# Moving the last stage's first block into the last unit of attention, on one core

## The chip, the cores and the metric

The kernel runs on one core of one Trainium2 chip. Its time is the device time in microseconds (us) of one launch, median of several runs. TensorE is PE in the profile (its weight loads are PEld), VectorE is DVE, ScalarE is ACT, GpSimd is POOL, and SyncE, which here issues every DMA, is SP. SPq, DVEq and PEq are the instruction queues (sequencers) of those engines.

## What is computed

Two transformer-like layers over x of shape [4, 2048, 256], all in 32-bit floats:

```python
xn = layernorm(x)
x  = x + attention(xn) + gated_ffn(xn)        # 16 heads of 16 channels, softmax over 2048 keys
xn = layernorm(x)
x  = x + recurrence(xn) + tanh_ffn(xn)        # per-token softmax over 8 heads, decayed scan over tokens
```

## The kernel before

The kernel has three stages, and between them all five engines meet at a barrier, `end_phase`: each drains its queue, raises the semaphore `phase_done` and waits until all five have.

**Stage 1** makes normalised x, queries, keys, values and the gated feed-forward. Queries, keys and x with the feed-forward added go to DRAM scratch (`scratch_q`, `scratch_k`, `scratch_x`); the values stay on chip in `v_all`.

**Stage 2** is attention: 64 units numbered 0 to 63, each two heads by 1024 queries. A unit has 16 key tiles `kt`. For each tile PE makes four score blocks (`scores`, [128 keys, 512 queries], in three PSUM banks in turn), ACT takes the exponential of each (`exponentials`, into `probs`), and PE multiplies the exponentials by the values (`weigh`, called through `burst`, three bursts for two tiles, two tiles late). Beside that PE makes scores once more for the units ahead, and DVE takes their row maxima (`max_scores`, `maxima`; four more PSUM banks). Values carry a column of ones, so the output of a unit has 16 rows of sums of values and one row of softmax sums for each head. When a unit is done, at `kt == 2` of the next one, ACT copies its output from PSUM (`copy_output`, tile `o_head`), and SP stores it to `scratch_o` (`store_output`). Unit 63 has no units ahead of it: PE and DVE do no maxima in it. After the loops ACT copies and SP stores unit 63's own output.

**Stage 3** is everything after attention, in 16 blocks of 512 tokens (`c` counts them, four to a batch). The softmax sums of all heads are read from `scratch_o` into `recip`, DVE inverts them, they go to `scratch_r`, and from there each block reads its share, spread over the channels, into `a_sum`. For one block POOL multiplies (`attention_normal`: `a_raw` by `a_sum`), ACT rounds to the high part (`attention_hi`), POOL makes the low part (`attention_lo`), PE projects with 24 matmuls of 256 columns (`project_out`), DVE adds the residual and takes the moments (`residual`) and inverse roots (`roots`), ACT normalises (`residual_normal`), PE transposes (`xn_transposes2`), ACT and DVE split that into high and low parts (`evacuate_t2`, `norm_lo`). Then `step` does the rest of the block, from the 24 q matmuls on, with the projection of the next block inside it. Before the first `step` all of this stands by itself for block 0. Batch 3's last two heads, whose sums come last, are inverted apart (`last_sums`).

Each engine runs its queue in order: what stands behind a waiting instruction waits as well. The order between engines is set by semaphores written out by hand. SP, after the last unit:

```python
sp.wait_ge(recip_ready, 1)                       # line 503
...
store_output(LOOP, 3)
sp.wait_ge(o_stored[0], 64 * (NU // 3 + 1) + OPEN_DMA)
end_phase(sp, 2)
```

## Time and profile before

| what | us |
|---|---|
| median of 3 runs | 3603.99 (3597.79 to 3604.12) |
| the profiled execution, time | 3594.74 |
| the same, span of the profile | 3592.9 |
| stage 2's last matmul ends, from the span's start | 2963.8 |
| stage 3's first q matmul starts | 3006.32 |

The span is what the profile covers of one execution; that execution's time is 1.84 us more. Over the span PE is busy 3428.8 us (95%), DVE 3282.3 (91%), ACT 2628.0 (73%) and POOL 676.0 (19%), but these shares are averages over stages with different limits. The profile also has, for each stretch, the clock that TensorE was granted: 1.00 is 2.4 GHz, 0.50 is 1.2 GHz. Busy columns come in the order PE, PEld, DVE, ACT, POOL, with the number of instructions in brackets.

### The profile page before, as it was taken

The page shows a single profiled execution, that of the slowest core. Times are in us where ns is not written, and L with a number is a line of the kernel's source. Part 1 is how long each engine was busy: PE and PEld are TensorE (multiplying, and loading weights), DVE is VectorE, ACT ScalarE, POOL GpSimd, SP SyncE. Part 2 cuts the span into 40 slices and gives each one's busy share as a digit, 9 for nine tenths or more (in the row PEclk, how much of TensorE's full clock was granted, in tenths as well). Part 3 has the DMA queues.
Part 4 walks back from the last instruction along what each step waited for, and adds up shares of the span by engine and source line. Part 5 has one row for each costly group of instructions (what it writes and reads, how often), then busy time and mean ns, then how long its engine had stood idle before and what let it go on. Part 6 is the DMA issues. An engine that isn't in the chain of part 4 may idle for free.

```text
span 3592.9 us, 81867 instructions
## 1 busy us (share of the span) xinstructions
PE 3428.8 (95%) x29136; PEld 1792.7 (50%) x29136; DVE 3282.3 (91%) x6289; ACT 2628.0 (73%) x4874; POOL 676.0 (19%) x383
## 2 busy tenths in 40 slices
PE   7999799999999999999999999999999995999996
PEld 5666444444444444444444444444444444878785
DVE  8999699999999999999999999999999953788785
ACT  2333268888888888888888888888888883555653
POOL 6888500000000000000000000000000002455554
PEclk9999789999999999999999999999999997999998
DMA  4444501211111211111121111112111102122110
GB/s 143 140 132 126 140 3 23 39 26 23 24 25 23 33 32 24 23 24 23 24 40 25 24 23 25 23 25 40 24 23 24 23 14 75 43 65 70 49 59 24
DMA packets 91916, 159.12 MB, mean 44 GB/s; under 512 B 18569, under 2 KB 54665, under 8 KB 85121
## 3 DMA queue, kind: packets, MB, share of 16 engines
q1 hardware_dynamic: 91520, 153.86, 19.4%
q8 instruction: 247, 4.05, 0.5%
q14 instruction: 149, 1.21, 0.1%
HBM read 93.01 MB, written 60.82 MB: 43 GB/s over the span
## 4 chain that ended last, share of the span: by engine, by line
PE 74%; issue 7%; POOL 6%; DVE 4%; POOLq 3%; ACT 3%; DVEq 2%; DMA 1%; SPq 0%; ACTq 0%
PE psum L678 31%; PE psum L656 21%; PE psum L665 19%; PE psum L593 3%; POOLq L1329 3%; POOL parts L1334 1%; POOL r_cos L1330 1%; POOL r_sin L1328 1%; POOL x_in L1338 1%; DVE stats L1170 1%; DVE psum L1229 1%; ACT xn L931 1%; ACT z L931 1%; DVEq L1168 1%; DVEq L1260 1%
## 5 line engine op out<-in xcount | busy, mean ns | idle before, releaser
L1106 DVE TENSOR_REDUCE max_part<-psum 128x1 f32<-128x512 f32 x4096 | 2474.4, 834 | 25.4 <-PE psum L656 25.0
L877 ACT ACTIVATE probs<-psum 128x512 f32<-128x512 f32 x4096 | 2154.6, 597 | 322.2 <-PE psum L665 317.3
L656 PE MATMUL psum<-k_stk,q_stk 48*128 48x512 f32 x4096 | 1493.0, 456 | 33.5 <-DMA k_stk<-scratch_k 22.2
L665 PE MATMUL psum<-q_stk,k_stk 50*128 50x512 f32 x4096 | 1458.4, 450 | 0.0
L678 PE MATMUL psum<-probs,v_head 128*32 128x340 f32 (+3 forms) x16384 | 1206.8, 389 | 0.1
L656 PEld LDWEIGHTS psum<-k_stk,q_stk 48*128 48x128 f32 x4096 | 659.2, 187 | 566.3 <-issue 415.2
L665 PEld LDWEIGHTS psum<-q_stk,k_stk 50*128 50x128 f32 x4096 | 650.2, 185 | 433.5 <-ACT probs L877 385.1
L678 PEld LDWEIGHTS psum<-probs,v_head 128*32 128x32 f32 x16384 | 376.7, 108 | 462.3 <-issue 439.8
L1368 POOL COPY v_head<-v_all 128x512 f32 (+1 forms) x32 | 19.6, 614 | 2337.7 <-ACT o_head L805 2337.7
L805 ACT ACTIVATE parts<-r_cos 128x512 fp32r<-128x512 f32 x64 | 40.1, 626 | 247.7 <-POOL r_cos L1330 247.7
L960 ACT ACTIVATE q<-psum,col 128x512 f32<-128x512 f32 x64 | 44.2, 690 | 134.3 <-PE psum L593 134.3
L574 PE MATMUL psum<-xn_t,w_qk 128*128 128x512 f32 x256 | 114.7, 601 | 4.8 <-DMA wf_v<-in_wf_v 4.8
L1053 DVE SCALAR_TENSOR_TENSOR x_mix<-x_dif,mu,xn_t 128x512 f32<-128x512 f32 x64 | 101.4, 1643 | 4.8 <-POOL x_dif L1317 4.8
L1383 POOL TENSOR_TENSOR a_raw<-a_raw,a_sum 128x1024 f32<-128x1024 f32 x16 | 38.4, 2397 | 314.0 <-DMA a_sum<-scratch_r 314.0
L1328 POOL TENSOR_TENSOR r_sin<-r_sin,sin_t 128x512 f32<-128x512 f32 x64 | 88.1, 1376 | 32.0 <-DVE r_sin L1072 32.0
L1334 POOL TENSOR_TENSOR parts<-r_cos,parts 128x512 fp32r<-128x512 f32 x64 | 92.7, 1458 | 0.0
L593 PE MATMUL psum<-w_hi_o,o_hi 128*128 128x256 f32 x256 | 73.9, 289 | 15.6 <-POOL o_lo L1393 15.6
L1330 POOL TENSOR_TENSOR r_cos<-r_cos,r_sin 128x512 f32<-128x512 f32 x64 | 86.2, 1347 | 9.6 <-issue 0.9
L1393 POOL TENSOR_TENSOR o_lo<-o,o_hi 128x2048 fp32r<-128x2048 f32 x16 | 73.6, 4603 | 60.1 <-ACT o_hi L805 60.1
L574 PEld LDWEIGHTS psum<-xn_t,w_qk 128*128 128x128 f32 x256 | 49.2, 193 | 61.1 <-issue 60.3
L805 ACT ACTIVATE o_hi<-o 128x2048 fp32r<-128x2048 f32 x16 | 30.7, 1917 | 60.7 <-DVEq L1299 60.4
L1195 DVE TENSOR_TENSOR xc<-psum,xc 128x512 f32<-128x512 f32 x32 | 20.9, 688 | 57.0 <-PE psum L593 47.5
(152 smaller groups left out, 3405.1 us busy)
## 6 DMA issues: line engine op xcount, KB each, us to landing
q_stk<-scratch_q SPq DMA_DIRECT2D x192, 128.0 KB, 4.3
k_stk<-scratch_k SPq DMA_DIRECT2D x192, 128.0 KB, 7.6
scratch_q<-parts SPq DMA_DIRECT2D x32, 512.0 KB, 3.6
scratch_k<-parts SPq DMA_DIRECT2D x32, 512.0 KB, 4.1
scratch_o<-o_head SPq DMA_DIRECT2D x256, 34.0 KB
x_in<-in_x SPq DMA_DIRECT2D x16, 512.0 KB, 3.9
scratch_x<-x_in SPq DMA_DIRECT2D x16, 512.0 KB, 2.9
a_raw<-scratch_o SPq DMA_DIRECT2D x32, 256.0 KB
```

Of the source, the lines that this page charges most:

```text
L574: last = mm(dst, weights[:, kt, cols], moving[:, kt, offset:offset + CH], start=(kt == 0), stop=(kt == n_k - 1))
L593: last = mm(dst, stationary(i, k).bitcast(F32R), moving(m, k).bitcast(F32R), start=(n == 0), stop=(n == len(pairs) - 1))
L656: mm(psum[:, NST + n % NMX, :], q_stk[buffer(u)][rows, q0:q0 + P].bitcast(F32R), k_stk[buffer(u)][rows, k0:k0 + 512].bitcast(F32R), start= ...
L665: mm(psum[:, n % NST, :], k_stk[buffer(j)][rows, kt * P:(kt + 1) * P].bitcast(F32R), q_stk[buffer(j)][rows, q0:q0 + 512].bitcast(F32R), st ...
L678: last = mm(psum[32 * c:32 * c + 32, 7, q0:q1], v_head[buffer(j)][:, score_head(c), kt, :], probs[kt % NP][:, c * 512 + q0:c * 512 + q1], ...
L877: nc.scalar.activation(probs[kt % NP][:, c * 512:(c + 1) * 512], psum[:, n % NST, :], ACT.Exp, scale=HD ** -0.5).then_inc(st_free[n % NST], 1)
L1053: last = v.scalar_tensor_tensor(x_mix[p][:, which, ct, :], x_dif[:, ct, :], mu[:, which, ct:ct + 1], xn_t[p][:, ct, 0:CH], ALU.mult, ALU.add)
L1106: v.tensor_reduce(max_part[g_off % 3][:, row, chunk:chunk + 1], psum[:, NST + n % NMX, :], AX.X, ALU.max)\
L1328: g_.tensor_tensor(r_sin[j][:, :], r_sin[j][:, :], sin_t[:, c * CH:(c + 1) * CH], ALU.mult)
L1329: pool.drain()
L1330: g_.tensor_tensor(r_cos[j][:, :], r_cos[j][:, :], r_sin[j][:, :], ALU.add).then_inc(rot_ready, 1)
L1334: g_.tensor_tensor(parts[j][:, 1, :].bitcast(F32R), r_cos[j][:, :], parts[j][:, 0, :], ALU.subtract).then_inc(lo_ready, 1)
```

## The change

Four parts, all around the second barrier.

1. The sums are inverted in three pieces. `recip` takes the first 48 heads (96 partitions of 1024), read in SP's unit 62 and written back in SP's unit 63; `more_sums` the next 14 (112 partitions of 256); `last_sums` the last two, now fetched in `step` 0 and stored in `step` 1.
2. Block 0 of stage 3 runs inside unit 63: SP loads `a_raw` for blocks 0 and 1 and all four `xc` in its unit 62, and the four `a_sum` in its unit 63; ACT has the high parts of blocks 0 and 1 ahead of `kt` 6 and 8 and the normalisation ahead of `kt` 14; PE projects block 0 behind the scores of tiles 8 and 9, into PSUM banks 3 and 4, which the maxima have left; PE transposes behind the last scores, ahead of the last burst. POOL and DVE do their parts behind their own unit loops, ahead of the barrier.
3. SP no longer waits, ahead of the second barrier, for unit 63's stores to land. The wait stands in `load_last_sums`.
4. On-chip memory is laid out anew, so that what block 0 needs lies over `v_all`, and `o_head0` lies above everything that stage 3 writes.

```diff
+        bank_first = {("op", 0, 0): 3, ("op", 0, 1): 4, ("t", 0, 0): 5, ("t", 0, 1): 3}
+        ROOTS_FIRST = 6
...
+            def load_nearly_all():
+                sp.wait_ge(v_ready, NU // 2)
+                sp.wait_ge(weights_split, len(weight_shapes))
+                for j in range(3):
+                    sp.wait_ge(o_stored[j], 64 * (NEARLY // 3) + OPEN_DMA)
+                sp.dma_start(recip, scratch_o[0:NEARLY, HD, :].rearrange("g (u q) -> g u q", u=2)).then_inc(sums_in[0], 16)
+                load_raw(0, 0)
+                load_raw(0, 1)
+                for c in range(NC):
+                    load_x(0, c)
+
+            def divide_nearly_all():
+                sp.wait_ge(recip_ready[0], 1)
+                sp.dma_start(scratch_r[0:NEARLY, :].rearrange("g (u q) -> g u q", u=2), recip).then_inc(recip_out[0], 16)
+                sp.wait_ge(recip_out[0], 16)
+                load_sums(0, 0)
+                load_sums(0, 1)
+
             def unit(turn, j):
+                if is_last(turn, j + 1):
+                    load_nearly_all()
+                if is_last(turn, j):
+                    divide_nearly_all()
                 if j > 0:
                     store_output(turn, j - 1)
...
+            sp.dma_start(more_sums, sums).then_inc(sums_in[1], 16)
+            sp.wait_ge(recip_ready[1], 1)
+            sp.dma_start(scratch_r[NEARLY:NG - 2, :].rearrange("g (u q) -> g u q", u=8), more_sums).then_inc(recip_out[1], 16)
             store_output(LOOP, 3)
-            sp.wait_ge(o_stored[0], 64 * (NU // 3 + 1) + OPEN_DMA)
             end_phase(sp, 2)
...
+            def load_last_sums():
+                sp.wait_ge(o_stored[0], 64 * (NU // 3 + 1) + OPEN_DMA)
...
# PE
+            def first_projection():
+                end = max_number(NU, 0, 0)
+                for n in range(end - NMX, end):
+                    pe.wait_ge(mx_free[n % NMX], n // NMX + (1 + OPEN))
+                pe.wait_ge(weights_split, len(weight_shapes))
+                project_out(Banks(pe, ring3, "head", 0), 0, 0)
...
+                    if is_last(turn, j) and kt == 8:
+                        first_projection()
...
             run_units(pe, unit)
+            xn_transposes2(Banks(pe, ring3, "head", 0), 0, 0)
             for third in range(3):
                 burst(LOOP, 3, KT - 2, third)
...
# ACT
+                    if is_last(turn, j) and kt in (6, 8):
+                        attention_hi(0, (kt - 6) // 2)
+                    if is_last(turn, j) and kt == 14:
+                        residual_normal(0, 0)
...
             run_units(act, unit)
+            evacuate_t2(Banks(act, ring3, "head", 0), 0)
             copy_output(LOOP, 3)
...
# DVE
+            dve.wait_ge(v_ready, NU // 2)
             residual(Banks(dve, ring3, "head", 0), 0, 0)
-            roots([0])
+            roots([0], ROOTS_FIRST)
+            dve.wait_ge(sums_in[1], 16)
+            v.reciprocal(more_sums, more_sums).then_inc(recip_ready[1], 1)
             norm_lo(Banks(dve, ring3, "head", 0), 0, 0)
-            dve.wait_ge(sums_in, 32)
-            v.reciprocal(last_sums[:, :], last_sums[:, :]).then_inc(recip_ready, 1)
+            end_phase(dve, 2)
...
# POOL
+            attention_normal(0, 0)
+            attention_lo(0, 0)
+            attention_normal(0, 1)
+            attention_lo(0, 1)
+            end_phase(pool, 2)
```

What the engines' queues hold is shown below in rows of one kind of instruction each, with the line, the operation, the tiles and the count.

ACT from the end of unit 62's last tiles on, before: 64 exponentials, the copy of unit 62's output, the 56 exponentials of unit 63's tiles 2 to 15, the copy of unit 63's output, and then block 0 of stage 3.

```order
L877 ACTIVATE probs<-psum 128x512 x64
L805 ACTIVATE o_head<-psum 128x512
L877 ACTIVATE probs<-psum 128x512 x56
L805 ACTIVATE o_head<-psum 128x512
L805 ACTIVATE a_hi<-a_raw 128x1024
L931 ACTIVATE xn<-xc,nt 128x256 x4
L805 ACTIVATE xn_hi<-psum 128x512 x2
L805 ACTIVATE a_hi<-a_raw 128x1024
L960 ACTIVATE q<-psum,col 128x512 x4
```

The same place now.

```order
L851 ACTIVATE o_head<-psum 128x512
L923 ACTIVATE probs<-psum 128x512 x16
L851 ACTIVATE a_hi<-a_raw 128x1024
L923 ACTIVATE probs<-psum 128x512 x8
L851 ACTIVATE a_hi<-a_raw 128x1024
L923 ACTIVATE probs<-psum 128x512 x24
L944 ACTIVATE xn<-xc,nt 128x256 x4
L923 ACTIVATE probs<-psum 128x512 x8
L851 ACTIVATE xn_hi<-psum 128x512 x2
L851 ACTIVATE o_head<-psum 128x512
L1005 ACTIVATE q<-psum,col 128x512 x4
```

Two high parts and the normalisation now stand among the 56 exponentials, and the split of the transposes ahead of the last copy.

SP from unit 62's negated maxima on (`neg_t`), before.

```order
L481 DMA scratch_o<-o_head 17x512 x4
L501 DMA wa<-scratch_o 124x1x1024
L504 DMA scratch_r<-wa 124x1024
L481 DMA scratch_o<-o_head 17x512 x4
L519 DMA a_raw<-scratch_o 128x1x512
L520 DMA a_sum<-scratch_r 128x1x512
```

The same queue now, from the loads in SP's unit 62 to the first loads behind the barrier.

```order
L519 DMA wa<-scratch_o 96x1x1024
L504 DMA a_raw<-scratch_o 128x1x512 x4
L498 DMA xc<-scratch_x 128x4x256 x4
L493 DMA scratch_o<-o_head 17x512 x4
L468 DMA scratch_n<-neg_t 4x32x32
L472 DMA q_stk<-scratch_n 2x1024 x2
L527 DMA scratch_r<-wa 96x1024
L510 DMA a_sum<-scratch_r 128x1x512 x4
L493 DMA scratch_o<-o_head 17x512 x4
L553 DMA wa<-scratch_o 112x1x256
L555 DMA scratch_r<-wa 112x256
L493 DMA scratch_o<-o_head 17x512 x4
```

Nine loads have moved ahead of the store of unit 61, and the write-back and four loads ahead of the store of unit 62; the loads of block 2 now follow the last store directly, with the barrier between.

PE now, from the last value burst of unit 63's loop to the first q matmul. Before, the same bursts stood there without the transposes among them, and the projection's 24 matmuls and the transposes behind the last of them.

```order
L718 MATMUL psum<-probs,v_head 32x342 x4
L607 MATMUL psum<-ident,xn 128x128 x8
L718 MATMUL psum<-probs,v_head 32x340 x4
L718 MATMUL psum<-probs,v_head 32x172 x4
L718 MATMUL psum<-probs,v_head 32x170 x4
L718 MATMUL psum<-probs,v_head 32x342 x4
L633 MATMUL psum<-xn_hi,w_hi_q 128x512
```

Behind the last burst there is now nothing but the q matmuls.

## Rows read from the trace of the kernel before

**Rows 1.** Busy time by stretch: from:to, length, each engine, granted clock, DMA, GB/s.

```profile
2964.00:2989.00 25.00, 0.00 (x0) 0.00 (x0) 0.00 (x0) 1.51 (x2) 4.14 (x2) 0.56 0.49 129
...
3006.30:3011.15 4.85, 4.83 (x11) 3.79 (x12) 0.35 (x1) 0.82 (x2) 2.37 (x1) 0.50 0.20 47
3011.40:3014.15 2.75, 2.75 (x13) 2.25 (x12) 0.00 (x0) 1.38 (x2) 0.00 (x0) 1.00 0.46 134
3014.20:3017.00 2.80, 2.80 (x25) 2.79 (x24) 0.69 (x1) 0.69 (x1) 0.00 (x0) 1.00 0.42 159
```

**Rows 2.** The chain that ended last, 2960 to 3010: start, length, what.

```profile
2961.29 2.48 PE psum L678 x40
...
2974.63 8.85 DMA a_sum<-scratch_r
...
2986.07 1.06 ACT a_hi L805
...
2989.79 4.99 PE psum L593 x24
...
3000.76 2.08 ACT xn L931 x4
3002.89 1.98 PE psum L567 x8
```

**Rows 3.** The chain once more, over 2850 to 3200: the block's dense part.

```profile
3006.32 17.88 PE psum L593 x78
```

**Rows 4.** Timeline of ACT in unit 63: start, length, then [idle before].

```profile
2930.98 3.09 ACT L877 ACTIVATE probs<-psum 128x512 f32<-128x512 f32 x6
2934.31 28.10 ACT L877 ACTIVATE probs<-psum 128x512 f32<-128x512 f32 x50 [0.23 <-PE psum L665]
2963.86 0.60 ACT L805 ACTIVATE o_head<-psum 128x512 f32<-128x512 f32 x1 [1.45 <-PE psum L678]
```

**Rows 5.** Timeline of PE in unit 63: one value burst.

```profile
2947.72 0.78 PE L678 MATMUL psum<-probs,v_head 128*32 128x342 f32 x8
```

**Rows 6.** Timeline of DVE: the constants' last row, and the reciprocal.

```profile
2914.59 0.15 DVE L1159 TENSOR_TENSOR v_bias<-v_scale,col 128x4 f32<-128x4 f32 x1
2951.95 6.55 DVE L1162 RECIPROCAL wa<-wa 124x1024 f32<-124x1024 f32 x1 [37.21 <-DMA wa<-scratch_o]
```

**Rows 7.** Timeline of SP's queue around the last units.

```profile
2879.23 0.53 SPq L460 DMA_DIRECT2D q_stk<-scratch_n  x2
...
2964.48 1.27 SPq L481 DMA_DIRECT2D scratch_o<-o_head  x4
...
2978.88 8.74 SPq L513 DMA_DIRECT2D xc<-scratch_x  x3
...
3010.16 0.60 SPq L520 DMA_DIRECT2D a_sum<-scratch_r  x1
```

**Rows 8.** What SP's queue waited for, 2926 to 3012: us, times, longest.

```profile
SPq L316 <- DMA scratch_o<-o_head: 6.7, 1, 6.7
...
SPq L519 <- DMA scratch_r<-last_sums: 1.0, 1, 1.0
```

**Rows 9.** Timeline of POOL: block 2's `attention_normal`.

```profile
3017.72 2.40 POOL L1383 TENSOR_TENSOR a_raw<-a_raw,a_sum 128x1024 f32<-128x1024 f32 x1 [8.84 <-DMA a_sum<-scratch_r]
```

**Rows 10.** SP's drain at both barriers (min/median/max ns, first and last start).

```profile
L316 SPq DRAIN  x2: 7/7/7, 410.4 to 2972.5; - x2
```

**Rows 11.** Around the first barrier: SP's key loads, and PE's first use of them.

```profile
402.58 3.25 SPq L438 DMA_DIRECT2D k_stk<-scratch_k  x6
415.30 1.22 PE L656 MATMUL psum<-k_stk,q_stk 48*128 48x512 f32 x4 [22.15 <-DMA k_stk<-scratch_k]
```

**Rows 12.** Busy time by stretch again, columns as in the first group.

```profile
2965.00:2966.00 1.00, 0.00 (x0) 0.00 (x0) 0.00 (x0) 0.00 (x0) 0.00 (x0) 1.00 0.21 82
3038.00:3041.70 3.70, 0.00 (x0) 0.00 (x0) 3.66 (x8) 0.25 (x1) 3.64 (x2) 1.00 0.06 24
3041.80:3045.00 3.20, 3.20 (x8) 2.53 (x9) 3.20 (x4) 0.35 (x1) 0.00 (x0) 0.51 0.00 0
```

More of the change, by code:

```diff
@@ L107, in build @@
         probs = [sb(f"probs{n}", [P, S]) for n in range(NP)]
-        o_head = [sb(f"o_head{j}", [P, 512]) for j in range(NOUT)]
+        o_rest = [sb(f"o_head{j}", [P, 512]) for j in range(1, NOUT)]
         max_part = [sb(f"max_part{i}", [P, KT, 4]) for i in range(NOUT)]
@@ L112, in build @@
         neg_t = [sb(f"neg_t{j}", [P, 32]) for j in range(NOUT)]
+        below_last = words[first] + words[attn]
+        o_head = [sb("o_head0", [P, 512])] + o_rest
         attn.close()
@@ L129, in build @@
         xn2_lo = [sb(f"xn2_lo{p}", [P, DT, CH]) for p in range(2)]
+        stats2 = [sb(f"stats2{i}", [P, TT, 6]) for i in range(2)]
+        mv2 = sb("mv2", [P, 2, TT, 2])
+        nt2 = sb("nt2", [P, 2, 2, TT])
+        assert words[second] <= NG * KT * HD
+        o2_lo, o2_hi = sb("o2_lo", [P, IT, CH]), sb("o2_hi", [P, IT, CH])
         q2 = [sb(f"q2{p}", [P, IT, CH]) for p in range(2)]
@@ L140, in build @@
         f2 = [sb(f"f2{p}", [P, TT, D]) for p in range(2)]
-        stats2 = [sb(f"stats2{i}", [P, TT, 6]) for i in range(2)]
-        mv2 = sb("mv2", [P, 2, TT, 2])
-        nt2 = sb("nt2", [P, 2, 2, TT])
+        assert words[second] <= below_last
         second.close()
@@ L337, in run_units, with is_last @@
                 unit(LOOP, j)
+        def is_last(turn, j):
+            return isinstance(turn, int) and PERIOD * turn + j == NU - 1
         def buffer(j):
@@ L712, in _, with project_out, xn_transposes2 @@
             pe.wait_ge(w12_free, 2)
+            def project_out(banks, turn, c):
+                pe.wait_ge(at_ready, turn * NC + (c + 1))
+                for pair in range(2):
+                    by_token2(banks, ("op", c, pair), pair, (a_hi[c % 2], a_lo[c % 2]), "out", DT)
+            def xn_transposes2(banks, turn, c):
+                pe.wait_ge(xn2_ready, turn * NC + (c + 1))
+                for ct in range(DT):
+                    transposes(banks, ("t", c, ct), xn2, lambda src, t: src[:, t, ct * P:(ct + 1) * P])
+            def first_projection():
[4 more added lines that the diff above has]
+                project_out(Banks(pe, ring3, "head", 0), 0, 0)
             def unit(turn, j):
@@ L884, in copy_output, with attention_hi, evacuate_t2, normalise2 @@
                 copy(o_head[j % 3][:, :], psum[:, 7, :]).then_inc(po_free[j % 3], 1)
+            def attention_hi(turn, c):
+                act.wait_ge(at_full, turn * NC + (c + 1))
+                copy(a_hi[c % 2][:, :, :].bitcast(F32R), a_raw[c % 2][:, :, :]).then_inc(at_hi_ready, 1)
+            def evacuate_t2(banks, c):
+                for ct in range(DT):
+                    item = ("t", c, ct)
+                    copy(xn2_hi[c % 2][:, ct, :].bitcast(F32R), banks.arrived(item)).then_inc(xn2_hi_ready, 1)
+            def normalise2(dst, src, i):
+                for t in range(TT):
+                    last = nc.scalar.activation(dst[:, t, :], src[:, t, :], ACT.Identity,
+                                                bias=nt2[:, 1, i, t:t + 1], scale=nt2[:, 0, i, t:t + 1])
+                return last
+            def residual_normal(turn, c):
+                act.wait_ge(roots_ready, turn * NC + (c + 1))
+                normalise2(xn2, xc[c % NC], 0).then_inc(xn2_ready, 1)
             def unit(turn, j):
@@ L1299, in step @@
                 dve.drain().then_inc(o2_full, 1)
+                if segment == "head" and c == 0:
+                    dve.wait_ge(sums_in[2], 16)
+                    v.reciprocal(last_sums[:, :], last_sums[:, :]).then_inc(recip_ready[2], 1)
             run_dense(dve, SEG3, step)
```

112 lines of the change are left out of this document (38 added, 74 removed).

## The prediction, as it was made before the changed kernel ran

> **What bounds the kernel now.** I read the chain of work that ended last first, because the change touches one place only: the step from attention to the last stage. PE's last value matmul ends at 2961.29 + 2.48 = 2963.8, its first q matmul starts at 3006.32 [rows 2, 3]. That is 42.5 us in which the chain goes through ACT's copy, the landing of the last stores (6.7 us, [rows 8]), the landing of the spread sums (8.85), POOL, PE's projection (4.99), DVE, ACT and PE's transposes, one after the other [rows 2]. PE is idle throughout the first 25 us of it, its clock falls to 1.2 GHz, and the q phase begins at that clock: 12 matmuls (by their weight loads) in 4.85 us, against 12 in 2.75 us at 2.4 GHz right behind them [rows 1].
>
> The second thing to read is who sets the time in unit 63, for the work goes there. ACT runs 50 exponentials in 28.10 us, 0.562 each, without a gap between them [rows 4], so PE always has the next scores ready: ACT is the bound there, and whatever is put into its queue costs its full length. From the first q matmul on every wait is for work of stage 3 itself, so an earlier start moves the rest along unchanged.
>
> **The change, part by part.**
>
> *Are the inputs in time?* SP's unit 62 begins behind the loads of unit 62's maxima, which end at 2879.8 [rows 7]. It adds nine loads: sums, four raw, four x. Three x loads took 8.74 us to issue with the queue full [rows 7], so I allow 14 us, to 2894; the store behind them is due then, and the next thing that matters, the maxima of unit 63, stands right ahead of the constants that DVE finishes at 2914.7 [rows 6]. Cost 0, covered by 20 us. DVE is through its constants at 2914.7 and can invert at once: 6.55 us, as the length is 1024 elements as before [rows 6], to 2921.4. Then SP writes back. No row has this landing; the nearest are 1.0 us for 16 KB and 6.7 us for the o_head stores [rows 8]. I take 3 us (384 KB in rows of 4 KB, between the two and nearer to the first, as the second writes 68 rows in four stores) and keep both ends. Then two broadcast loads for block 0, 1.3 us to issue; landing took 3017.7 - 3010.8 = 7.0 us for block 2 [rows 7, 9] and 8.85 us from issue at worst [rows 2]. So block 0's sums are there at 2921.7 + 3 + 1.3 + 7.0 = 2933, POOL's product (2.40) at 2935.4; with both worst ends (6.7, and 8.85 from issue, so 8.25 from its end) 2940.4. ACT gets to `kt` 6, 16 exponentials behind the first in rows 4, at 2934.31 + 10 x 0.562 = 2939.9. So no wait, or 0.5 us in the worst case. Behind SP's wait for the write-back stands the store of unit 62's output, due at 2931: by then SP has issued its four broadcast loads (2924.7 + 2.6 = 2927.3), and with 6.7 us of landing it is just through. Nobody waits for that store but the read of `more_sums`.
>
> *What unit 63 gains in length.*
> - The two high parts on ACT: 1.06 us each for a copy of 1024 columns [rows 2]; neighbours on ACT overlap a little (an exponential of its own takes 0.6 and follows at 0.562), so I take 1.0 each, 2.0 together.
> - POOL must do block 0's low part and then block 1's product, 2.40 us each at most [rows 9], before the second high part: 4.8 us from the end of the first. ACT needs 8 x 0.562 = 4.5 us to get there. Wait 0.3.
> - The projection, 24 matmuls of 256 columns: block 1's took 2.80 us at 2.4 GHz, the last stretch of [rows 1]. It stands behind score block 4 of tile 9 and a burst of 0.78 [rows 5]. When PE issues that score, ACT has three blocks ahead, 1.7 us. The next score reaches ACT after 0.23 (that score) + 0.75 (burst) + 2.8 + 0.3 (the next score and its semaphore) = 4.1. ACT starves for 2.4 us. Between 0 (if PE's slack were usable in advance; it isn't, since only three banks exist) and the full 2.8.
> - The normalisation ahead of `kt` 14: 2.1 [rows 2]. It needs DVE's roots, 3000.76 - (2989.79 + 4.99) = 6.0 us behind the projection's end [rows 2]; ACT comes there 16 exponentials, 9.0 us, after it. No wait, 3 us to spare.
> - The transposes: 1.98 at 1.2 GHz [rows 2], so 1.0 at 2.4. They stand ahead of PE's last bursts, and PE's last 2.48 us run into the copy, so all of it shows. ACT's split of them fits into the 1.45 us in which ACT waits for PE today [rows 4].
> Sum: 2.0 + 0.3 + 2.4 + 2.1 + 1.0 = 7.8 us. Bounds 5.5 and 9.
>
> *The gap that remains.* From PE's last value matmul: 0.1 to the copy, 0.60 copy [rows 4], 1.27 for the four stores' issue [rows 7], some 0.3 for drain, semaphores and PE's start: 2.3 us in place of 42.5. Gain 40.2. This counts on SP's drain not waiting for stores in flight. The drain took 7 ns at both barriers [rows 10]. At the first it began at 410.4, while the key loads issued up to 405.8 were still out: PE, which waits for them, started at 415.30 [rows 11]. Those were loads, not stores, but nothing in the queue tells them apart. The landing that this takes off the path is 6.7 us [rows 8].
>
> The Trainium skill (DMA: Bandwidth & Descriptors, Anatomy of one DMA) speaks against so large a saving: it fits a transfer's time as about 2.0 us and its bytes over 436 GB/s, an estimate of 2.1 us for 34 KB, mostly completion. By that the removed wait is worth 2.1 us and the whole gain is 4.6 us less. The row of this trace has 6.7 us and decides.
>
> *The clock.* If PE comes back after 2.3 us it should find 2.4 GHz: 1 to 2 us after its stop at 2963.8 the granted clock was still 1.00 [rows 12]. The 12 matmuls at 1.2 GHz then cost 2.75 us in place of 4.85 [rows 1]: gain 2.1 us. It reaches the chain, as the 17.88 us up to the logits are PE's [rows 3].
>
> *The last sums.* Their reciprocal moves from the idle start of DVE's step 0 to its end, where DVE is busy: -0.35 us, my estimate from 6.55 us for 1024 elements (32 elements and a fixed part) [rows 6]. They are fetched some 9 us after the barrier and needed some 40 us later; SP's wait for them in step 1 ends about 10 us before its next load is due. Cost 0. `more_sums` is inverted on DVE (256 / 1024 x 6.55 = 1.6 us) ahead of the last copy, with DVE otherwise idle. Its read stands where the full read stood, and that had landed at 2951.95 [rows 6]; it is needed by 2969, since DVE's low part of the transposes and its barrier stand behind it. Cost 0 with 17 us of cover; beyond that it would delay the barrier one for one.
>
> **Sum.** 40.2 - 7.8 + 2.1 - 0.35 = 34.1, rounded to 34 us. The profiled execution took 3594.74 us, so it would take 3560.7. The median before is 3604.0, 9 us above that execution, and the runs lie between 3597.8 and 3604.1. I predict for the median: 3604 - 34 = 3570 us.
>
> **Rivals.**
> - *The clock falls in the short gap.* For: after a pause of 3.7 us or more with 1.00 all through it, PE came back to 0.51 at 3041.8 [rows 12], so a fall can come just as PE resumes. Against: 2.3 us is clearly shorter. It returns the 2.1 us: gain 32, 3572 us. Chance 0.14. The Trainium skill (TensorE: Matmul & The Clock Gate, What's actually happening) calls the throttled state the default, released by activity, which speaks for a fall after any pause that it counts as idle; the last two of rows 12 agree with it, the first does not contradict it.
> - *The barrier does not open early.* SP's drain waits for the stores after all, so the change does not do what it says in its third part. For: rows 11 shows loads only. Price 6.7 us, and then PE stands for 9 us and the 2.1 us of clock go as well: gain 25.3, 3579 us. Chance 0.06.
> - *Unit 63 hides more.* If PE catches up so that ACT hardly starves, or the waits fall together, the insert costs 5.5 and not 7.8: gain 36.4, 3568 us. Chance 0.08.
> - *The sums come late: slower.* ACT waits at `kt` 6 inside its queue, and all exponentials, PE and the rest behind it. Sums come 4.5 us before they are needed by my count. Each us later than that costs one; it turns into a loss when they are 34 + 4.5 = 38.5 us late, that is when a broadcast load that lands in 7 to 9 us [rows 2, 9] takes over 45 us, or SP is held as long ahead of it. Nothing in the trace does that. At 42 us late the time would be 3608. Chance 0.02.
>
> **Chances and range.** My forecast 0.70, the rivals 0.14, 0.06, 0.08 and 0.02. The range reaches from the hidden insert together with the lower runs (3597.8 - 36.4 = 3561) to the closed barrier (3579). About 0.2%, 7 us, is what a measurement of this kernel can tell from no change. Faster 0.97, same 0.01, slower 0.02.
>
> **What would show it.** In the profile after: ACT without a long wait at `kt` 6, and one of some 2.4 us behind tile 9; the last value matmul some 7.8 us later than 2963.8; the first q matmul 2.3 us behind it, at about 2974; SP's loads of block 2 issued at once behind the last store; the granted clock 1.00 from 2965 to 2990; the 17.88 us up to the logits shortened to 15.8. It would be wrong if PE started q more than 5 us behind its last burst, if ACT stood at `kt` 6 or 14, or if a later stretch gave time back: the blocks behind step 0 should keep their lengths.

## The result, and the profile after

| kernel | median, us | runs | ratio to before, 95% |
|---|---|---|---|
| before | 3601.14 (3597.79 to 3604.12) | 4 | |
| after | 3569.01 (3566.76 to 3573.46) | 4 | 0.9913 (0.9895 to 0.9930) |
| after, once more | 3570.04 (3568.07 to 3573.45) | 5 | 0.9920 (0.9906 to 0.9933) |

The change makes the kernel 32 us faster; 3570 (3561 to 3579) was forecast. The profiled execution after took 3569.04 us, with a span of 3567.2 (before: 3594.74 and 3592.9).

I compare the traces by two stretches that every kernel here has. **M1** runs from ACT's copy of unit 62's output to the first q matmul of stage 3: 2930.51 to 3006.32 before = 75.8 us, 2932.93 to 2979.55 after = 46.6. **M2** runs from there to POOL's addition of block 0's feed-forward: 3036.99 before, 3009.72 after, so 30.7 and 30.2. At its own place the change gives 75.8 + 30.7 - 46.6 - 30.2 = 29.7 us. The ends of the stretches, before and after (M1 ends at 3006.32, [rows 3], and after in the timeline of PE below):

```profile
2930.51 0.60 ACT L805 ACTIVATE o_head<-psum 128x512 f32<-128x512 f32 x1
3036.99 2.34 POOL L1398 TENSOR_TENSOR xc<-xc,f 128x1024 f32<-128x1024 f32 x1 [13.28 <-ACT f L989]
```

```profile
3009.72 2.35 POOL L1452 TENSOR_TENSOR xc<-xc,f 128x1024 f32<-128x1024 f32 x1 [11.46 <-ACT f L1034]
```

M2 varies by 0.5 us from one execution to the next: the kernel after, once more, has 30.7, and its gain at that place is 29.2.

**A later stretch gives time back.** The prediction counted it as a sign of being wrong if the blocks behind step 0 did not keep their lengths, and they do not quite. The same addition of the last block, before and after:

```profile
3547.36 2.41 POOL L1398 TENSOR_TENSOR xc<-xc,f 128x1024 f32<-128x1024 f32 x1
```

```profile
3521.60 2.41 POOL L1452 TENSOR_TENSOR xc<-xc,f 128x1024 f32<-128x1024 f32 x1
```

From block 0's addition to this one it is 510.4 us before and 511.9 after, 1.5 us more, and 0.1 more behind it. Block 1's addition comes 34.0 us behind block 0's and not 33.4. There the clock is low for 6.8 us after (the row below), and for 3.4 before [rows 12]. In the six traces with 6.8 us at that place this distance is 34.0 to 34.6, in the eight with 3.4 us 33.2 to 33.4.

```profile
3013.00:3019.60 6.60, 5.13 (x13) 4.03 (x14) 6.55 (x12) 0.69 (x1) 1.37 (x1) 0.52 0.00 0
```

The other 0.9 us is spread over the blocks behind, some 0.07 us each, and in every trace with block 0 inside unit 63; no run separates its cause. So the change is worth 29.7 - 1.6 = 28.1 us by these two traces, and 27.6 by after_again. The profiled times differ by 25.7, as unit 63 also began 2.4 us later after (2932.93 against 2930.51).

The timeline of ACT from unit 62's copy to unit 63's (start, length, what, and in brackets the idle time before it):

```profile
2932.93 0.60 ACT L851 ACTIVATE o_head<-psum 128x512 f32<-128x512 f32 x1
...
2936.73 5.59 ACT L923 ACTIVATE probs<-psum 128x512 f32<-128x512 f32 x10 [0.23 <-PE psum L705]
2942.20 1.06 ACT L851 ACTIVATE a_hi<-a_raw 128x1024 fp32r<-128x1024 f32 x1
...
2948.07 1.06 ACT L851 ACTIVATE a_hi<-a_raw 128x1024 fp32r<-128x1024 f32 x1 [0.53 <-POOL a_raw L1430]
2949.03 3.02 ACT L923 ACTIVATE probs<-psum 128x512 f32<-128x512 f32 x6
2953.19 1.09 ACT L923 ACTIVATE probs<-psum 128x512 f32<-128x512 f32 x2 [1.14 <-PE psum L705]
2958.03 3.04 ACT L923 ACTIVATE probs<-psum 128x512 f32<-128x512 f32 x6 [3.76 <-PE psum L705]
...
2966.83 2.06 ACT L944 ACTIVATE xn<-xc,nt 128x256 f32<-128x256 f32 x4
2968.80 3.02 ACT L923 ACTIVATE probs<-psum 128x512 f32<-128x512 f32 x6
2972.38 1.08 ACT L923 ACTIVATE probs<-psum 128x512 f32<-128x512 f32 x2 [0.57 <-PE psum L705]
...
2977.32 0.60 ACT L851 ACTIVATE o_head<-psum 128x512 f32<-128x512 f32 x1 [1.36 <-PE psum L718]
```

Read it against [rows 4]. The 50 exponentials that stood there without a gap now have the two high parts, the normalisation and four waits between them. From copy to copy it is 44.39 us, where it was 33.35: the insert costs **11.0 us**, not 7.8. There is no wait at `kt` 6 (2942.20) nor for the roots at `kt` 14 (2966.83). Behind the projection ACT waits 3.76 us where I had 2.4. The wait of 1.14 us is none of the projection's: it ended at 2953.19, ahead of PE's first projection matmul, in the first of the two low-clock stretches shown below.

```profile
2954.38 0.42 PE L633 MATMUL psum<-w_hi_out,a_hi 128*128 128x256 f32 x1
```

The inputs were in time. SP's queue, and POOL's first product:

```profile
2923.86 0.33 SPq L527 DMA_DIRECT2D scratch_r<-wa  x1
2926.86 2.53 SPq L510 DMA_DIRECT2D a_sum<-scratch_r  x4
```

```profile
2932.82 2.37 POOL L1430 TENSOR_TENSOR a_raw<-a_raw,a_sum 128x1024 f32<-128x1024 f32 x1 [113.33 <-DMA a_sum<-scratch_r]
```

The write-back landed 2.7 us after its issue ended (I took 3), and POOL starts at 2932.8 (I had 2933). That agreement is in part luck: everything here runs 2.4 us later than in the trace before, and the broadcast landed about 4.7 us after its second load was issued (2926.86 + 1.25), where I had 7.0.

Busy time by stretch, columns as in [rows 1]:

```profile
2926.00:2951.00 25.00, 23.82 (x201) 9.15 (x200) 0.00 (x0) 23.32 (x45) 8.86 (x4) 1.00 0.17 55
2951.00:2956.00 5.00, 5.00 (x40) 2.70 (x40) 0.00 (x0) 2.14 (x5) 0.57 (x1) 0.66 0.00 0
2956.00:2972.00 16.00, 14.77 (x125) 6.64 (x124) 7.13 (x26) 13.24 (x26) 0.00 (x0) 0.99 0.03 8
2972.00:2976.00 4.00, 4.00 (x30) 2.14 (x32) 0.65 (x2) 2.28 (x4) 0.00 (x0) 0.63 0.00 0
2976.00:2980.00 4.00, 1.65 (x30) 0.93 (x19) 0.69 (x2) 0.60 (x1) 0.00 (x0) 1.00 0.02 5
2980.00:2990.00 10.00, 10.00 (x57) 8.59 (x56) 2.33 (x5) 2.76 (x4) 0.00 (x0) 1.00 0.35 114
```

This is what I had not expected: inside attention the clock falls to 1.2 GHz twice, from about 2951.1 to 2954.5 and from 2971.6 to 2975.0. In the gap at the barrier (2977 to 2979.5) it does not fall, and the q phase runs at 2.4 GHz. The timeline of PE shows each of its pauses in this time:

```profile
2943.80 1.47 PE L705 MATMUL psum<-q_stk,k_stk 50*128 50x512 f32 x3 [0.23 <-ACT probs L923]
2949.67 1.47 PE L705 MATMUL psum<-q_stk,k_stk 50*128 50x512 f32 x3 [0.86 <-ACT probs L923]
2969.43 1.47 PE L705 MATMUL psum<-q_stk,k_stk 50*128 50x512 f32 x3 [1.23 <-ACT probs L923]
2979.55 0.50 PE L633 MATMUL psum<-xn_hi,w_hi_q 128*128 128x512 f32 x1 [2.35 <-SPq L324]
```

The last row is the gap: 2.35 us, forecast 2.3. The two falls come 1.4 and 2.1 us after the pauses of 0.86 and 1.23 us ended (1.8 and 2.6 in after_again); behind the pause of 2.35 us there is none. The Trainium skill (TensorE: Matmul & The Clock Gate, What's actually happening) says that the hardware looks at activity in windows that run free of the program, so that the place of a change of clock varies. That the same program has its falls at different distances from the same pauses agrees with this; why the longer pause has no fall behind it, no run here shows.

The chain of waits behind the gap:

```profile
2979.28 0.22 SPq L324
...
2981.59 10.58 DMA a_sum<-scratch_r
...
2992.30 2.40 POOL a_raw L1430
...
2994.73 1.06 ACT a_hi L851
...
2998.25 0.48 ACT lg L1017
```

It no longer goes through q, as in [rows 3]. It goes through the sums of **block 2**: SP issues them behind the barrier, they land 10.58 us later, POOL multiplies, and ACT's high part of block 2 stands in ACT's queue ahead of `gate` and the logits `lg`. ACT is through with q at 2986.1 and waits 8.60 us for POOL. So the fast q phase ends in a wait, and M2 is 0.5 us shorter (0.0 in after_again), not 2.1. The distances show how near this chain was. In the kernel after, POOL's addition follows the product of block 2 by 17.42 us. Before, that product started 11.40 us behind the first q matmul, so the sums alone would have asked for 28.8 us of M2's 30.7: a faster q could gain 1.85. After, the product comes 12.75 us behind it, 1.35 later, which leaves 0.5.

### The profile page after: what moved, and what is told of

Same layout as the page of the kernel before. It is cut to its first block, busy times and chain, and to the rows that moved or that the text cites. A ratio compares the mean times of both kernels' runs of the same rounds, so it can differ in the third digit from the quotient of the medians.

```text
span 3567.2 us, 81840 instructions
## 1 busy us (share of the span) xinstructions
PE 3432.6 (96%) x29136; PEld 1792.5 (50%) x29136; DVE 3284.9 (92%) x6290; ACT 2626.5 (74%) x4874; POOL 676.7 (19%) x383
## 4 chain that ended last, share of the span: by engine, by line
PE 73%; issue 7%; POOL 6%; DVE 4%; ACT 3%; POOLq 3%; DVEq 2%; DMA 1%; SPq 0%; ACTq 0%
PE psum L718 31%; PE psum L696 21%; PE psum L705 19%; POOLq L1378 3%; POOL parts L1383 1%; POOL r_cos L1379 1%; POOL r_sin L1377 1%; PE psum L633 1%; POOL x_in L1387 1%; DVE psum L1273 1%; DVE stats L1214 1%; ACT xn L944 1%; ACT z L944 1%; DVEq L1212 1%; DVEq L1306 1%
## 5 line engine op out<-in xcount | busy, mean ns | idle before, releaser
L696 PE MATMUL psum<-k_stk,q_stk 48*128 48x512 f32 x4096 | 1494.3, 456 | 33.4 <-DMA k_stk<-scratch_k 21.7
L851 ACT ACTIVATE o_hi<-o 128x2048 fp32r<-128x2048 f32 x16 | 30.7, 1917 | 60.5 <-DVEq L1345 60.4
L633 PE MATMUL psum<-w_lo_o,o_hi 128*128 128x256 f32 x256 | 73.3, 286 | 0.0
```

The source lines that it names most:

```text
L633: last = mm(dst, stationary(i, k).bitcast(F32R), moving(m, k).bitcast(F32R), start=(n == 0), stop=(n == len(pairs) - 1))
L696: mm(psum[:, NST + n % NMX, :], q_stk[buffer(u)][rows, q0:q0 + P].bitcast(F32R), k_stk[buffer(u)][rows, k0:k0 + 512].bitcast(F32R), start= ...
```

## The experiments

All measured values, with the low-clock stretches between unit 62's copy and the middle of the q phase. Single times are those of the profiled execution; those of one kernel spread by 5 to 15 us, so the stretches M1 and M2 decide, not the times.

| kernel | M1 | M2 | at 1.2 GHz, us long | time of that execution |
|---|---|---|---|---|
| before | 75.8 | 30.7 | the gap, start of q | 3594.74 |
| after | 46.6 | 30.2 | 3.4 and 3.4 in unit 63 | 3569.04 |
| after_again | 46.6 | 30.7 | 3.4 and 3.4 in unit 63 | 3571.38 |
| e_barrier_waits | 53.1 | 29.8 | the same two, start of q | 3574.65 |
| e_before_early_barrier | 71.5 | 30.3 | the gap, start of q | 3585.08 |
| e_norm_split | 46.5 | 30.2 | the same two | 3566.23 |
| e_hi_late | 42.3 | 30.1 | none | 3563.56 |
| e_hi_late_again | 42.2 | 30.1 | 3.4 in q | 3570.75 |
| e_before_spare_copies | 75.8 | 30.3 | the gap, start of q | 3596.62 |
| e_loads_early | 46.5 | 28.5 | the same two | 3569.30 |
| e_proj_split | 48.1 | 30.3 | 6.8 in unit 63 | 3573.26 |
| e_all | 46.3 | 28.5 | 6.8 in unit 63 | 3579.77 |
| e_hi_late_loads_early | 45.3 | 29.9 | 6.8 in unit 63, 3.4 in q | 3569.29 |
| e_split_sooner | 45.4 | 28.5 | 6.8 in unit 63 | 3574.17 |

**1. The third part of the change undone** (e_barrier_waits).

```diff
             store_output(LOOP, 3)
+            sp.wait_ge(o_stored[0], 64 * (NU // 3 + 1) + OPEN_DMA)
             end_phase(sp, 2)
```

> The changed kernel with the wait for unit 63's stores put back ahead of the barrier. From the copy of unit 62's output to the first q matmul the changed kernel took 46.6 us (75.8 before). If the early barrier is worth the landing alone: 46.6 + 6.7 = 53.3 us, PE then stands for 9 us, is back at 1.2 GHz and the 12 first q matmuls take 4.85 us in place of 2.8. If SP's drain had waited for the stores anyway: 46.6, no change.

M1 is 6.5 us longer. What SP's queue waited for, and PE's first q matmul:

```profile
SPq L324 <- DMA scratch_o<-o_head: 6.7, 1, 6.7
```

```profile
2983.90 0.79 PE L634 MATMUL psum<-xn_hi,w_hi_q 128*128 128x512 f32 x1 [8.83 <-SPq L324]
```

So the drain does not wait for stores in flight, and the landing of these is worth 6.5 us. Here PE stood for 8.83 us and q began at 1.2 GHz, and yet M2 is 0.4 us shorter (29.8), so that the net gain of the early barrier is 6.1 us. That does not show that the low clock in q is free. The chain that ended last goes through q here and not through the sums, whose product by POOL comes 9.5 us behind the first q matmul and not 12.75:

```profile
2983.90 17.00 PE psum L634 x78
```

```profile
2993.39 2.40 POOL L1431 TENSOR_TENSOR a_raw<-a_raw,a_sum 128x1024 f32<-128x1024 f32 x1 [43.92 <-DMA a_sum<-scratch_r]
```

In the kernel after the loads of block 2 are issued while unit 63's stores are still in flight, here behind them.

The prediction had an estimate of 2.1 us beside the row's 6.7 for this landing. The Trainium skill (DMA: Bandwidth & Descriptors, Anatomy of one DMA) fits about 2.0 us plus the bytes over 436 GB/s to one transfer issued through GpSimd, which makes an estimate of 2.1 us for 34 KB. These are four stores of 34 KB each, issued by SP; the row and this run have 6.7 and 6.5 us, and the measurement decides.

**2. The third part alone** (e_before_early_barrier): before, with the barrier's wait moved ahead of the read of the last sums and `o_head0` laid above stage 3's tiles.

```diff
             store_output(LOOP, 3)
-            sp.wait_ge(o_stored[0], 64 * (NU // 3 + 1) + OPEN_DMA)
             end_phase(sp, 2)
...
+            sp.wait_ge(o_stored[0], 64 * (NU // 3 + 1) + OPEN_DMA)
             last_row = scratch_r[NG - 2:NG, :].rearrange("g (p q) -> g p q", p=P // 2)
```

> The kernel before with only the third part of the change: no wait for unit 63's stores ahead of the barrier, the wait ahead of the read of the last sums instead (and o_head0 laid above stage 3's tiles). First theory: 75.8 - 6.7 = 69.1 us from the copy of unit 62's output to the first q matmul, PE cold as before. Rival: the loads of block 0 are issued into the stores' traffic and land later, so that 2 us or more of it are given back: 71 us or more.

M1 falls by 4.3 us and not by 6.7. The chain shows who took the rest:

```profile
2947.15 6.56 DVE wa L1165
2953.73 9.31 DMA scratch_r<-wa
...
2965.12 9.96 DMA a_sum<-scratch_r
```

Without the wait for `o_head` the write-back of the inverted sums was late next: it landed 9.31 us after DVE had ended, and SP waited for it for 1.7 us. The fetch of the sums then took 9.96 us against 8.85 in [rows 2]. The remedy took away one wait of two that ran side by side; in the kernel after the second is gone too, since block 0's sums are back in DRAM at 2926.9, 52 us ahead of the barrier's end.

**3. The normalisation spread** over the four exponentials of tile 14 (e_norm_split), so that PE need not pause for 2.1 us of ACT at once.

```diff
-                    if is_last(turn, j) and kt == 14:
-                        residual_normal(0, 0)
                     for c in range(4):
+                        if is_last(turn, j) and kt == 14:
...
+                            row = nc.scalar.activation(xn2[:, c, :], xc[0][:, c, :], ACT.Identity,
...
                         exponentials(turn, j, kt, c)
```

> The changed kernel with the four rows of the normalisation ahead of kt 14 spread over the four exponentials of tile 14, one ahead of each, in place of all four in a block of 2.1 us. First theory (pauses of PE that ACT's inserts force): the second fall of the clock (2971.8 to 2975.0 in the changed kernel) goes away, 46.6 - 1.7 = about 44.9 us from copy to first q matmul, a little less if PE's slack takes up part of the rows. Rival (no relation): the fall stays, 46.6 +- 0.3.

M1 is the same within 0.1 us. PE has two pauses of 0.31 and 0.47 us there in place of the one of 1.23, and both falls stay, 3.4 us long each. So the pause of 1.23 us is not needed for the second fall.

**4. The second high part later** (e_hi_late), ahead of tile 10 and not 8, that is in the time in which ACT starves behind the projection.

```diff
-                    if is_last(turn, j) and kt in (6, 8):
-                        attention_hi(0, (kt - 6) // 2)
+                    if is_last(turn, j) and kt in (6, 10):
+                        attention_hi(0, (kt - 6) // 4)
```

> The changed kernel with the second high part (block 1) ahead of kt 10 in place of kt 8. The changed kernel's clock fell to 1.2 GHz from 2951.5 to 2954.8, 2 us behind a pause of 0.9 us that PE made while ACT waited for POOL and copied. First theory (the fall comes from pauses that ACT's inserts force on PE): no fall around tile 8 and 9, and the copy lies in the time in which ACT starves behind the projection: 46.6 - 1.7 (clock) - 1.5 (wait and copy) = about 43.5 us from copy to first q matmul. Rival (the fall has to do with the projection or comes by itself): the clock falls all the same, 45.1 us.

M1 falls by 4.3 us, much more than the 1.06 us of the high part that is now hidden and the 0.53 us of waiting for POOL ahead of it. The falls of the clock are gone, and I put the rest, 2.8 us, down to them. By stretch:

```profile
2943.00:2953.00 10.00, 9.78 (x88) 4.88 (x85) 0.00 (x0) 9.08 (x17) 4.94 (x3) 1.00 0.04 12
2953.00:2960.00 7.00, 7.00 (x59) 3.42 (x61) 5.30 (x24) 4.80 (x10) 2.10 (x1) 1.00 0.00 0
2960.00:2972.00 12.00, 10.77 (x117) 4.86 (x109) 3.03 (x5) 10.61 (x21) 0.00 (x0) 1.00 0.04 11
```

PE's pause of 0.86 us ahead of the second high part is gone, and with it the first fall. The second is gone as well, although the pause of 1.23 us is there.

**5. Is ACT full?** (e_before_spare_copies). I had called ACT the bound of unit 63. The kernel before, with one copy of 128 columns on ACT ahead of each tile of unit 63 from the fifth on, 12 copies:

```diff
+                    if isinstance(turn, int) and turn == LOOP and j == 3 and kt >= 4:
+                        copy(spare[:, :], ident[:, :])
```

> The kernel before, with one small extra copy on ACT (128 columns, into a tile that nobody reads) ahead of each of unit 63's tiles 4 to 15: 12 copies of about 0.2 us each. Read: from the start of the copy of unit 62's output to the end of unit 63's last exponential, 31.9 us before. If ACT is the bound of unit 63, as the prediction said: 31.9 + 2.4 = 34.3 us or more. If ACT has slack (exponentials that find their scores ready follow each other at 0.48 to 0.49 us in the changed kernel's trace, and at 0.56 in the steady pace): at most 32.4.

The timeline of ACT, first copy (the last starts at 2963.02):

```profile
2937.81 0.31 ACT L806 ACTIVATE spare<-ident 128x128 f32<-128x128 f32 x1
```

12 copies at 0.31 us are 3.7 us, and from the copy of unit 62's output to the last exponential it takes 32.4 us in place of 31.9. So ACT had room for 3.2 of them. (M1 is 75.8 as before only because the stretch behind the last copy came out 0.6 us shorter.) The spacing shows it: the six exponentials at 2949.03 in the trace after, whose scores were all there, take 3.02 us together and 0.60 each, so they start every (3.02 - 0.60) / 5 = 0.48 us. The 50 in [rows 4] start every 0.56. What looks like a full engine there is one that starts each instruction when PE hands over a bank and is just through when the next comes. In the trace before it is PE that has no gap (first column; ACT is the fourth):

```profile
2934.54:2950.00 15.46, 15.46 (x139) 5.82 (x131) 0.00 (x0) 14.54 (x29) 0.00 (x0) 1.00 0.10 36
```

**6. The sums of block 2 ahead of the barrier** (e_loads_early), to see whether the late sums swallow the fast q phase.

```diff
+            sp.wait_ge(xn2_ready, 1)
+            load_raw(0, 2)
+            load_sums(0, 2)
             store_output(LOOP, 3)
             end_phase(sp, 2)
...
-                if there(segment, c + 2):
+                if there(segment, c + 2) and not (segment == "head" and c == 0):
```

> The changed kernel with the four loads of block 2 (a_raw, a_sum) ahead of unit 63's last store and the barrier in place of behind it. In the changed kernel ACT waits 8.6 us in step 0 for POOL, which waits for these loads, and the softmax logits stand behind that on ACT. From the first q matmul to POOL's addition of block 0's feed-forward it took 30.2 us (30.7 before), although the q phase ran at 2.4 GHz. First theory (that wait swallowed the clock's gain): 28.5 us, and the kernel 1.7 us faster. Rival (DVE sets step 0 anyway): 30.2 still.

M2 falls to 28.5 us, 1.7 below the kernel after. ACT takes the high part right behind q and then waits for nothing but PE:

```profile
2986.97 1.06 ACT L854 ACTIVATE a_hi<-a_raw 128x1024 fp32r<-128x1024 f32 x1
2987.94 2.56 ACT L1017 ACTIVATE gate<-q,half_aug 128x512 f32<-128x512 f32 x4
2997.03 0.60 ACT L1020 ACTIVATE lg<-psum 128x512 f32<-128x512 f32 x1 [6.53 <-PE psum L829]
```

Against before, M2 is 2.2 us shorter (1.8 against the 30.3 of the two other kernels with the old order): about the 2.1 us of my term, once the wait behind it is away. More traces bear out both sides. In e_hi_late_loads_early (early sums) q began at 1.2 GHz and M2 is 29.9, 1.4 more than with a fast q, and e_barrier_waits, where q was slow and the sums came 3.3 us sooner behind its start, has 29.8. In e_hi_late_again (late sums) the clock was low in q for 3.4 us as well and M2 is 30.1, the same as without. **The clock in q costs time only where the sums of block 2 are early.**

**7. The projection in four pieces** of six matmuls, at slot 4 of the tile pair 8, slots 0 and 4 of pair 10 and slot 0 of pair 12 (e_proj_split), so that three banks of scores can cover each.

```diff
-                    if is_last(turn, j) and kt == 8:
-                        first_projection()
...
+            PIECES = [(8, 4), (10, 0), (10, 4), (12, 0)]
...
+                        if is_last(turn, j) and (kt, slot) in PIECES:
...
+                            projection_piece(n)
```

> The changed kernel with the first projection's 24 matmuls in four pieces of six, between score blocks of tiles 8, 10, 10 and 12, in place of one block behind tile 9. First theory (three score banks are all that ACT can live on, so a block of 2.9 us starves it, while pieces of 0.7 us fit between): 46.6 - 2 = about 44.5 us from the copy of unit 62's output to the first q matmul if the clock still falls, 42 to 43 if it does not. Rival (PE's work itself is the bound, wherever it stands): 46 or more.

It costs 1.5 us. Each piece still makes ACT wait, in six waits of 0.3 to 0.7 us for the four pieces, and the projection ends later, so that the roots are late:

```profile
2969.88 2.07 ACT L959 ACTIVATE xn<-xc,nt 128x256 f32<-128x256 f32 x4 [1.62 <-DVE nt L1246]
```

The first fall is gone here, though PE still pauses for 0.87 us ahead of it; a single fall of 6.8 us comes behind the wait for the roots (PE stands for 2.97 us).

**8. All four together** (e_all: edits 3, 4, 6 and 7).

> The changed kernel with all four edits: second high part ahead of kt 10, normalisation spread over tile 14's exponentials, projection in four pieces, block 2's loads ahead of the last store. Expected from the copy of unit 62's output to the first q matmul 41 us or less (42.3 with the late high part alone), no fall of the clock in it, and 28.5 us from there to POOL's addition of block 0's feed-forward. Rival: the pieces bring nothing once the late high part lies in the time in which ACT starved, 42.3 still.

M2 28.5 is that of edit 6; M1 46.3 has the late roots (1.61 us) and a fall of 6.8 us. Its time, 3579.77, says nothing of the edits: unit 62's output was copied at 2946.4 in it, against 2932.9 in the kernel after, and all that it lost lies before (last section).

**9. Five rounds of the kernel after and two mixtures.** after_again is the kernel after. e_hi_late_loads_early is edits 4 and 6. e_split_sooner has edit 6, the high parts ahead of tiles 4 and 8, and the pieces of edit 7 one tile pair sooner, `[(6, 4), (8, 0), (8, 4), (10, 0)]`, so that the roots come in time.

> The changed kernel itself, timed beside the two others. Expected 3569 us, 31 us under the kernel before; in its profile again 46.6 us from the copy of unit 62's output to the first q matmul, 30.2 us from there to POOL's addition of block 0's feed-forward, and the clock falling twice in unit 63. If the two falls are chance, they are not there and the first stretch is about 43.3 us.

> The changed kernel with the two edits that worked by themselves: second high part ahead of kt 10, block 2's loads ahead of the last store. If they add up: 42.3 us to the first q matmul and 28.5 us from there, 6.0 us less than the changed kernel's 46.6 + 30.2, so 3563 us. If the loads in unit 63 disturb it, or the fall of the clock comes back, 3566 to 3569 us.

> Block 2's loads ahead of the last store, high parts ahead of kt 4 and 8, and the projection in four pieces among the scores of tiles 6, 8, 8 and 10, two tiles sooner than in the split tried before, where DVE's roots came 1.6 us too late. If that lateness made the split lose: ACT finds the roots ready at kt 14 and the stretch to the first q matmul takes 40 to 42 us. If PE's work in pieces costs as much as in one block (each piece of 0.7 us behind two scores makes ACT wait 0.5 us, as seen): 43 to 46 us, no better than the late high part alone.

| kernel | median, us | ratio to before, 95% |
|---|---|---|
| after_again | 3570.04 (5 runs) | 0.9920 (0.9906 to 0.9933) |
| e_hi_late_loads_early | 3568.95 (5 runs) | 0.9911 (0.9897 to 0.9925) |
| e_split_sooner | 3567.35 (4 runs) | 0.9907 (0.9892 to 0.9922) |

No two can be told apart. after_again repeated both falls at the same places (M1 46.6 again). In e_split_sooner the roots were in time (ACT had no wait at tile 14), the first fall was gone, and the one behind tile 14 was there; M1 is 45.4, so the pieces cost as much as one block even with the roots in time. e_hi_late_loads_early issues in unit 63 what e_hi_late does, but its clock fell, behind the pause of 1.22 us:

```profile
2955.00:2968.00 13.00, 11.78 (x99) 4.80 (x97) 6.59 (x26) 11.20 (x23) 1.53 (x1) 1.00 0.04 10
2968.00:2976.00 8.00, 8.00 (x57) 3.80 (x60) 1.38 (x2) 4.32 (x9) 0.00 (x0) 0.57 0.38 131
```

Against e_hi_late that fall cost 45.3 - 42.3 = 3.0 us. It differs from e_hi_late in its transfers at that time, too (131 GB/s in the second row), so I took e_hi_late once more.

**10. e_hi_late once more, five rounds.**

> The kernel after with the second high part ahead of tile 10 in place of tile 8, the same program as in e_hi_late, taken once more. There the granted clock never fell in unit 63, and the time from ACT's copy of unit 62's output to the first q matmul was 42.3 us. In e_hi_late_loads_early, whose unit 63 issues the same instructions, it fell right behind PE's pause of 1.22 us and again in the q phase, and that time was 45.3 us. Theory A, the moved high part takes both falls away for good and the other trace was an exception that the earlier loads brought: no clock below 1.00 in the unit, 42.3 us again, first q matmul to POOL's addition 30.1 us. Theory B, the moved high part takes away only the first fall, the one that comes with the long starvation, and whether a second one comes behind PE's pause of 1.2 us differs from execution to execution: either 42.3 us without a fall or 44 to 46 us with one behind that pause, and never a fall before 2960. Either way its time should be 1.3 to 4.3 us under the kernel after, whose median was 3569 to 3570 us: 3565 to 3569 us, which five rounds can hardly tell from it.

M1 is 42.2, no fall in unit 63, and one in q:

```profile
2950.00:2980.00 30.00, 28.20 (x261) 13.14 (x253) 8.42 (x28) 24.95 (x49) 7.08 (x3) 1.00 0.03 9
...
2983.00:2987.00 4.00, 4.00 (x12) 3.09 (x12) 0.00 (x0) 1.38 (x2) 0.00 (x0) 0.57 0.43 135
```

So one program (e_hi_late, twice) had a low clock in q in one execution and none in the other. The first fall stayed away in all three traces with this edit. The median is 3565.96 us (3564.50 to 3570.75, 5 runs), ratio 0.9901 (0.9884 to 0.9918): the lowest of all, with an interval that overlaps that of the kernel after (0.9906 to 0.9933). It beats before; that it beats after is not shown by time.

## Why the prediction was right, and where its steps were off

- **The gap, 42.5 to 2.3 us: right.** 2.35 us; the early barrier is worth 6.5 us of it (experiment 1). The rival in which the barrier stays closed is out.
- **Inputs in time: right in the outcome**, and the rival of late sums is out. POOL's start fits within 0.2 us only because two differences cancel: the trace runs 2.4 us later, and the broadcast landed in 4.7 us and not 7.0.
- **The insert, 7.8 us: mis-sized, 11.0.** e_hi_late_again, whose unit 63 has no fall of the clock, gives the terms at full speed. Its insert is 40.0 - 33.35 = 6.7 us: 0.75 for the first high part (I had 1.0), 3.1 for the projection with the second high part hidden in it (2.4), 1.8 for the normalisation (2.1), and 1.0 left for the transposes (1.0). So the step that was mis-sized there is the projection: its 24 matmuls took 3.0 us and not 2.8, ACT ran out of scores 0.5 us behind its start and not 0.7, and got the next ones 0.6 us behind its end and not 0.3. With the 1.06 us of the second high part and the 0.53 us of waiting for POOL, which that edit hides, the insert would be 8.2. The rest of the 11.0, 2.8 us, is what I put down to the two falls: the prediction had no term for a clock that falls in unit 63. That is a difference and not a measurement by itself; the one fall of 6.8 us in e_hi_late_loads_early cost 3.0. The rival of an insert that hides more (5.5) is out.
- **"ACT is the bound there": wrong** (experiment 5). PE has no gap there, and 3.2 of 3.7 us of short copies cost nothing. The long inserts cost most of their length all the same, 0.75 of 1.06 and 1.8 of 2.06 us. My reading is that PE and ACT are coupled by three banks of scores, so that one long instruction on either stops the other: PE's pauses wait for ACT, and ACT's wait behind the projection is for PE. The terms came out usable by the coupling, not by the reason that I gave.
- **"Granted clock 1.00 from 2965 to 2990": wrong in unit 63**, where I had looked for no fall at all, right in the gap and in q. The rival had a fall in the short gap. In the two traces of the kernel after it came in dense work ahead of the gap instead; in 2 of the 10 traces with a gap of 2.3 us (e_hi_late_again, e_hi_late_loads_early) the clock was low in q as well, so the rival is not out, only cheap where block 2's sums are late.
- **The clock, 2.1 us: mis-sized, 0.5 and 0.0 in two executions.** q ran at 2.4 GHz as I said, but "it reaches the chain" failed. I read [rows 3], where PE's 17.88 us were last, and did not ask how near the next in line was. Block 2's sums were 1.85 us behind it, and with the early barrier they come 1.35 us later behind the start of q (experiment 6).
- **Blocks behind step 0 keep their lengths: wrong by 1.5 us.** 0.6 of it goes with a longer stretch of low clock in step 1; the rest is open.
- **The last sums: no cost seen.** `more_sums` is inverted at 2963.38 for 1.74 us (forecast 1.6) with DVE otherwise free.
- **The total: right by luck.** My sum was 34.1; the stretches give 29.7, and 28.1 with what the blocks behind give back. The median came out 1 us beside the forecast because I took it off 3604.0, the median of three runs; with nine runs before is 3599.5 and 3600.3, and 3600 - 28 = 3572 is within the spread of what was measured. Two errors of 4 to 6 us went against each other.

Open: why the clock falls where it does. The first fall is in all five traces (after, after_again, e_barrier_waits, e_norm_split, e_loads_early) that have both the pause of 0.86 us and the projection in one block behind it, and in none where either is missing (the three with the edit of e_hi_late alone or with early loads; e_proj_split, e_all and e_split_sooner). For the second, the pause of 1.2 us is neither needed (experiment 3) nor enough (e_hi_late, twice).

## What to carry to other kernels

When a phase is shortened, look up which wait ends second there and by how much: a gain up to that is kept, the rest turns into idle time on another queue. A record without gaps does not show that an engine is full: compare the distance between starts with that of a stretch whose inputs are all there, and settle the question with a few dummy instructions in one run. When a stretch has been made shorter, compare the lengths of the stretches behind it as well, for they can give some of it back. Place a long instruction of one engine into the wait that a long block of the other makes anyway, and judge changes of a few us by a stretch of the trace that all versions share, when single times spread by 5 us or more.

## What the runs showed of the hardware beside this

**The loop's ends cost a different time in each execution.** Attention's middle units run in a loop of 12 units per turn. POOL's copies of values mark every second unit, 77.3 us apart. Around one end of the loop, before and in after_again:

```profile
945.70 0.61 POOL L1368 COPY v_head<-v_all 128x512 f32 x1 [76.68 <-ACT o_head L805]
1025.09 0.61 POOL L1368 COPY v_head<-v_all 128x512 f32 x1 [78.77 <-ACT o_head L805]
```

```profile
946.98 0.62 POOL L1417 COPY v_head<-v_all 128x512 f32 x1 [76.68 <-ACT o_head L851]
1032.02 0.62 POOL L1417 COPY v_head<-v_all 128x512 f32 x1 [84.43 <-ACT o_head L851]
```

It took 79.4 us there and 85.0 here; 82.4 in the first trace of the kernel after and 85.2 in e_all, with the same loop. The clock goes with it: from 985 to 994 us, PE busy throughout, the granted clock was 1.00 in before, 0.81 in after, and 0.50 in after_again and in e_all. Four such ends lie in a launch, some 468 us apart. Their four distances above 77.3 us add up to 15.8 us before, 17.7 after, 18.7 in after_again, 21.2 in e_hi_late, 26.3 in e_hi_late_again and 31.5 in e_all. So 5.1 of the 7.2 us between the two executions of e_hi_late, which are one program, and all that e_all came late lie there.

**The same kind of landing differs widely.** From the end of DVE's inversion to the end of the write-back's landing it took 3.0 us in the kernel after (96 partitions) and 9.3 us in e_before_early_barrier (124 partitions). The broadcast of a block's sums, from the start of its last load's issue, took 8.85, 9.96 and 10.58 us right behind the barrier in three kernels, and about 5.3 us inside unit 63.
